# One even head turned by a transposing transfer, and the second layer reading its input where it lies

## Chip, cores and metric

The kernel runs on one core of one Trainium2 chip. The metric is the device time of the program in microseconds (us), as the median of several runs. Engines are named TensorE (PE in the profile, with its weight loads as PEld), VectorE (DVE), ScalarE (ACT), GpSimd (POOL) and SyncE (SP, whose queue issues all transfers).

## The reference

Two graph attention layers run one after the other on 32 graphs of 256 nodes with 256 features. Each is followed by a residual sum and a layer norm.

```python
def _L0_gnn_ref(x, graph_mask, gamma, beta, w_qkv, w_out, b_out):   # 8 heads of 64
    h = (x - mu) * rsqrt(var + 1e-05) * gamma + beta
    q, k, v = split(h @ w_qkv.T, 3)
    scores = einsum('bihd,bjhd->bhij', q, k) * 64 ** -0.5
    scores = where((graph_mask | eye)[:, None], scores, -1e9)
    out = einsum('bhij,bjhd->bihd', softmax(scores), v)
    return out @ w_out.T + b_out
def _L1_gnn_ref(x, adjacency_mask, Wq, Wk, Wv, Wo, bo):             # 4 heads of 64
    ...   # the same without the inner norm and the diagonal
x = _layernorm(x + _L0_gnn_ref(x, adj, ...))
x = _layernorm(x + _L1_gnn_ref(x, adj, ...))
```

## The kernel before

Every float32 product is made of float16 products. An operand is split into a high part (ScalarE casts it) and a low part (the rest, by VectorE or GpSimd), and TensorE sums high by high, high by low and low by high. So each value that goes into a product costs a turn on ScalarE and one on VectorE or GpSimd.

The work goes graph by graph: all 32 graphs of the first layer, then all 32 of the second. `mid` holds the first layer's result for all graphs in on-chip memory. Before the change, the second layer copies each graph out of `mid` twice by transfers: into `x_in` (input of the projections) and into `x_res` (residual).

Each engine has its queue written out by hand in a function `iteration(it)`, once for an even and once for an odd graph inside a hardware loop, and unrolled for the first four and the last few graphs of a layer. The engines meet through semaphores only. Heads go in pairs: the first layer has four pairs per graph, the second two. For each pair:

- TensorE makes the scores (`scores`, 12 products into the two `score_ps` banks of the pair's turn).
- VectorE masks them and takes row extremes (`mask_pair`, four tiles), and ScalarE takes exponentials into `prob` (`exponentials`, two per head).
- The probabilities must be turned (transposed) before they meet the values. The odd head is split first (`odd_high` on ScalarE, `odd_low` on VectorE or, for the pairs in `POOL_ODD`, on GpSimd) and then turned by one transposing transfer into `oddT`. The even head is turned by TensorE (`transpose_even`, line 1144, four transposes into the single bank `probT_ps`) and then split out of it (`even_high` line 777, `even_low` line 967).
- TensorE multiplies by the values (`values`, 24 short products into the single bank `value_ps`); VectorE inverts the sums and scales the result (`invert_sums`, `normalise_pair`).

Between these stand the chunks of a plan (`works` on TensorE, `high_parts` on ScalarE, `low_parts` on VectorE): the query/key projections of the next graph (QK, one per pair), value projections (V) and the output product of the graph two before (OUT_BEGIN and OUT). They alternate between the two banks `work_ps`, so a chunk may begin only when VectorE has read the chunk two before it (`work_read`).

`pairs_back(it, p, lag)` names the pair that lies `lag` pairs back. TensorE's order for each pair p was: scores of p, turn of p-1, values of p-2, chunks 2p and 2p+1.

At the start SyncE's queue loads all weights of both layers, one after the other, before it goes over the graphs.

Of the kernel before, what the change touches and what calls it, by code (L numbers as in the profile page):

```python
# [32 lines left out]
P = 128  # L33
# [18 lines left out]
PEEL = 4  # L52
POOL_ODD = ((1, 3), (0,))
# [43 lines left out]
class Graph:  # L97
# [22 lines left out]

    def halves(self, half):

        return self.n * (2 - self.layer.index) + GRAPHS * self.layer.index + half
# [41 lines left out]
def pairs_back(it, p, lag):  # L165

    if p >= lag:
        return Graph(it, 0), p - lag
    last = Graph(it, -1)
    return last, p - lag + last.layer.pairs  # L170
# [34 lines left out]
def slot_chunks(it, slot):  # L205

    return chunks(it, slot) if slot >= 0 else chunks(it.before(), it.before().layer.heads + slot)
# [21 lines left out]
def build(nc, x, adj, gamma, beta, wqkv0, wo0, bo0, wq1, wk1, wv1, wo1, bo1, out):  # L229
    with ExitStack() as ctx:  # L230
# [40 lines left out]
        oddT = [sb(f"oddT{turn}", [P, 2, NT, NT, P], F16) for turn in range(2)]  # L271
        inv_sum = sb("inv_sum", [P, 2, NT, 2])
# [64 lines left out]
        odd_loaded = [sem(f"odd_loaded{turn}") for turn in range(2)]  # L337
        values_done = sem("values_done")
# [29 lines left out]
        def of_values(array, ly):  # L368
# [4 lines left out]
                  for p in range(LAYER0.pairs)]  # L373
# [3 lines left out]
                   (weights1_loaded, (2 * ET + 2) * DMA, stage1, w1.w_hi[:, :, :], w1.w_lo[:, :, :]),  # L377
# [4 lines left out]
                       (1, 1): pieces[OUT_PIECE + 1:OUT_PIECE + 2], (2, 1): pieces[OUT_PIECE + 2:]}  # L382
# [32 lines left out]
        def by_chunk(tile):  # L415
            return tile[:, :, :].rearrange("p t (e n) -> p t e n", n=P)
# [5 lines left out]
        def _(sp):  # L422
            by_row = "(c p) n -> p c n"

            def load_input(g):

                if not g.live:
                    return
                if g.layer is LAYER0:
                    if due(g.n - 1):  # L430
                        sp.wait_ge(x_normed, g.n - 1)
                    src = nodes_of(x, g)
                else:
                    if g.after(-2).layer is LAYER1:
                        sp.wait_ge(h_lo_done, g.n - 1)
                    else:
                        sp.wait_ge(x_normed, g.n - 1)
                    if g.it.fixed and g.index < GRAPHS:
                        sp.wait_ge(stored[g.par], DMA * (g.index // 2 + 1))
                    src = mid_of(g)  # L440
                sp.dma_start(x_in[g.par][:, :, :], src).then_inc(x_loaded[g.par], DMA)
# [10 lines left out]
            def load_residual(g):  # L452

                if not g.live:
# [3 lines left out]
                src = nodes_of(x, g) if g.layer is LAYER0 else mid_of(g)  # L458
# [752 lines left out]
```

## Time and profile before

| | us |
|---|---|
| Median of 3 runs | 972.55 |
| Lowest and highest | 971.17, 972.58 |
| The profiled execution | 971.31 |
| Its span, first to last instruction | 969.6 |
| TensorE, VectorE, ScalarE, GpSimd busy | 917.7, 865.6, 840.0, 721.7 |

The page gives sums over the span. What the argument needs is finer: the order in time of the weight loads (PEld), since each product loads its weights just ahead of itself and the start of a load tells when TensorE has come to that step. The distance from one start to the next on an engine is called a turn below; it is shorter than the busy time of the instruction where instructions overlap in the pipeline.

### The profile page before, as it was taken

Reading aid. Unit: us, or ns where it says so; the run is one execution under the profiler, and the core shown is the slowest. Engines: PE = TensorE matmul, PEld = TensorE weight load, DVE = VectorE, ACT = ScalarE, POOL = GpSimd, SP = SyncE. Lnnn points to the kernel's source line nnn. Section 1 sums busy time; section 2 is a strip of 40 time slices with the busy share of each in tenths; the row PEclk is TensorE's granted clock in tenths of the full one; section 3 lists DMA queues with packets and bytes.
Section 4 is the critical chain, followed back from the end, with each engine's and each line's share of the span. In section 5 each row is a group of like instructions: output and inputs, shape, how many; then the busy total and the mean of one; then the engine's idle time right before and its main releaser. Section 6 shows DMA issues by size and latency. Waiting matters only on the chain. (4 is left out here: it accounts for less than half of the span.)

```text
span 969.6 us, 36863 instructions
## 1 busy us (share of the span) xinstructions
PE 917.7 (95%) x11904; PEld 718.3 (74%) x11904; DVE 865.6 (89%) x2952; ACT 840.0 (87%) x1801; POOL 721.7 (74%) x875
## 2 busy tenths in 40 slices
PE   1899999999999999999999999999999999999983
PEld 1667777777777777777777777778788888888772
DVE  3789999999999999999999999888899999999983
ACT  3788998899889989988998898888899999999883
POOL 5567777777777777777777776587787878788763
PEclk9999999999999999999999999999999999999996
DMA  7357776666666666666666677789888888888884
GB/s 200 70 120 147 140 145 138 146 137 142 142 140 144 136 150 133 143 140 147 136 143 143 140 153 138 150 161 196 184 190 208 192 201 200 197 200 194 185 169 100
DMA packets 434231, 151.22 MB, mean 156 GB/s; under 512 B 392449, under 2 KB 421633, under 8 KB 434177
## 3 DMA queue, kind: packets, MB, share of 16 engines
q1 hardware_dynamic: 434176, 150.53, 72.1%
q8 instruction: 30, 0.49, 0.2%
q14 instruction: 25, 0.20, 0.1%
HBM read 24.64 MB, written 8.39 MB: 34 GB/s over the span
## 5 line engine op out<-in xcount | busy, mean ns | idle before, releaser
L989 DVE CUSTOM_DVE_ANT_0 score_ps<-score_ps,mask 128x256 f32<-128x256 f32 x768 | 302.9, 457 | 49.1 <-PE score_ps L1129 42.2
L798 ACT ACTIVATE prob<-score_ps,low_max 128x256 f32<-128x256 f32 x768 | 306.5, 475 | 4.3 <-DVE low_max L989 4.0
L1055 PE MATMUL work_ps<-hT,w_hi 128*128 128x256 f16 x1536 | 262.1, 275 | 22.5 <-DMA hT<-h_split 20.4
L1055 PE MATMUL work_ps<-hT,w_lo 128*128 128x256 f16 x768 | 210.8, 274 | 0.0
L1055 PEld LDWEIGHTS work_ps<-hT,w_hi 128*128 128x128 f16 x1536 | 141.5, 98 | 43.5 <-issue 21.7
L777 ACT ACTIVATE probT_hi<-probT_ps 128x512 f16<-128x512 f32 x192 | 114.6, 597 | 63.8 <-PE probT_ps L1144 59.0
L650 POOL TENSOR_TENSOR prob_split<-prob,prob_split 128x512 f16<-128x512 f32 x96 | 111.5, 1162 | 60.2 <-ACT prob_split L786 60.2
L1055 PE MATMUL work_ps<-wo_hi,attnT 128*128 128x256 f16 x768 | 142.6, 274 | 10.0 <-DMA attnT<-attn_split 6.6
L909 DVE SCALAR_TENSOR_TENSOR qk_lo<-work_ps,qk_hi 128x512 f16<-128x512 f32 x192 | 131.6, 686 | 14.1 <-ACT qk_hi L733 13.1
L733 ACT ACTIVATE qk_hi<-work_ps 128x512 f16<-128x512 f32 x192 | 116.2, 605 | 26.7 <-PE work_ps L1055 26.7
L634 POOL TENSOR_TENSOR attn_split<-attn,attn_split 128x512 f16<-128x512 f32 x96 | 113.6, 1184 | 29.6 <-ACT attn_split L768 29.4
L1055 PE MATMUL work_ps<-w_hi,hT 128*128 128x512 f16 (+1 forms) x512 | 133.8, 326 | 0.0
L1144 PE MATMUL probT_ps<-ident,prob 128*128 128x128 f32 x768 | 125.8, 286 | 4.5 <-DVE probT_lo L967 3.7
L967 DVE TENSOR_TENSOR probT_lo<-probT_ps,probT_hi 128x512 f16<-128x512 f32 x192 | 126.8, 660 | 0.4 <-ACT probT_hi L777 0.4
L661 POOL TENSOR_SCALAR mask<-adj_in 128x512 f32<-128x512 uint8 x64 | 124.3, 1941 | 0.0
L786 ACT ACTIVATE prob_split<-prob 128x512 f16<-128x512 f32 x192 | 122.8, 640 | 1.1
L1144 PEld LDWEIGHTS probT_ps<-ident,prob 128*128 128x128 f32 x768 | 80.5, 140 | 44.9 <-issue 41.5
L989 DVE DVE_READ_ACCUMULATOR2_ANT low_max<- 128x1 f32 x768 | 108.8, 142 | 0.0
L1129 PE MATMUL score_ps<-qk_hi 64*128 64x256 f16 x768 | 106.6, 274 | 0.0
L1055 PE MATMUL work_ps<-wo_lo,attnT 128*128 128x256 f16 x384 | 105.3, 274 | 0.0
L1129 PE MATMUL score_ps<-qk_lo,qk_hi 64*128 64x256 f16 x768 | 104.6, 269 | 0.0
L1129 PE MATMUL score_ps<-qk_hi,qk_lo 64*128 64x256 f16 x768 | 104.6, 269 | 0.0
(65 smaller groups left out, 2480.3 us busy)
## 6 DMA issues: line engine op xcount, KB each, us to landing
x_in<-in_x SPq DMA_DIRECT2D x32, 256.0 KB, 2.9
x_res<-in_x SPq DMA_DIRECT2D x32, 256.0 KB, 2.8
mid<-y_out SPq DMA_DIRECT2D x32, 256.0 KB, 2.5
x_in<-mid SPq DMA_DIRECT2D x32, 256.0 KB, 2.5
x_res<-mid SPq DMA_DIRECT2D x32, 256.0 KB, 2.5
out<-y_out SPq DMA_DIRECT2D x32, 256.0 KB, 2.5
adj_in<-in_adj SPq DMA_DIRECT2D x64, 64.0 KB, 2.1
oddT<-prob_split SPq DMA_TRANSPOSE x192, 3.3
```

Source lines behind the costliest of these rows:

```text
L634: nc.gpsimd.tensor_tensor(attn_split[b][:, :, 1, :], attn[b][:, :, :], attn_split[b][:, :, 0, :], ALU.subtract).then_inc(attn_lo_done, 1)
L661: nc.gpsimd.tensor_scalar(mask[g.par][:, :, :], adj_in[g.par][:, :, :], BIG, BIG, ALU.mult, ALU.subtract).then_inc(mask_raw if g.layer is ...
L733: e = nc.scalar.activation(qk_hi[:, qk_place(g, c.index), :], ps[:, :], ACT.Copy, scale=1 / WSCALE)
L777: nc.scalar.activation(probT_hi[p % 2][:, :, :], in_two(probT_ps), ACT.Copy).then_inc(probT_hi_done, 1)
L786: nc.scalar.activation(prob_split[p % 2][:, 0], prob[p % 2][1][:, :, :], ACT.Copy).then_inc(odd_hi_done, 1)
L798: e = nc.scalar.activation(prob[p % 2][b][:, qt, :], score_ps[p % 2][b][:, qt * NODES:(qt + 1) * NODES], ACT.Exp, bias=low_max[:, p % 2, b ...
L909: e = nc.vector.scalar_tensor_tensor(out=qk_lo[:, qk_place(g, c.index), :], in0=ps[:, :], scalar=1 / WSCALE, in1=qk_hi[:, qk_place(g, c.in ...
L967: nc.vector.tensor_tensor(probT_lo[p % 2][:, :, :], in_two(probT_ps), probT_hi[p % 2][:, :, :], ALU.subtract).then_inc(probT_lo_done, 1)
L989: e = nc.vector.tensor_tensor_reduce(sc, sc, mask[g.par][:, qt, :], -SCALE, BIG, ALU.add, ALU.min, low_max[:, p % 2, b, qt:qt + 1])
L1055: m = nc.tensor.matmul(dst, a, b, start=n == 0, stop=n == len(mms) - 1)
L1129: m = nc.tensor.matmul(score_ps[p % 2][b][:, qt * NODES:(qt + 1) * NODES], q[rows, at, qt * P:(qt + 1) * P], k[rows, at, NODES:], start=n ...
L1144: m = nc.tensor.transpose(probT_ps[:, at:at + P], prob[p % 2][0][:, qt, kt * P:(kt + 1) * P], ident[:, :])
```

## The change

Three things are changed together.

1. In the first layer the even head of pair 3 (`MOVED`) is no longer turned by TensorE. ScalarE casts its high part out of `prob` (`moved_high`), VectorE subtracts (`moved_low`), SyncE turns both by one transposing transfer into `evenT`, and `values` reads from there.
2. The second layer reads `mid` where it lies: `load_input` and `load_residual` issue no transfer for it, `split_input` and `add_bias` take `mid_of(g)` as their source.
3. The order on all five engines is written anew. The first layer is written in halves of two pairs; the second layer's TensorE takes both scores first. The loads of the second layer's weights go behind the first graph's input (`load_late`), and their splitting is cut in four pieces within graph 0.

```diff
+MOVED = ((3,), ())
@@ SyncE
 def load_input(g):
-    if not g.live:
-        return
...
-        src = mid_of(g)
-    sp.dma_start(x_in[g.par][:, :, :], src).then_inc(x_loaded[g.par], DMA)
+    if not g.live or g.layer is LAYER1:
+        return
...
+def transpose_even(g, p):
+    if not g.live or not g.moved(p):
+        return
+    sp.wait_ge(even_lo_done, g.n + 1)
...
+    sp.dma_start_transpose(evenT[...], even_split[...]).then_inc(even_loaded, DMA)
@@ GpSimd, add_bias
+    if g.layer is LAYER0:
+        pool.wait_ge(res_loaded[g.par], DMA * (g.turn + 1))
+        source = x_res[g.par][:, :, :]
+    else:
+        pool.wait_ge(work_read, through(OUT, 0, g.after(-2)))
+        wait_for_mid(pool, g)
+        source = mid_of(g)
@@ ScalarE
+def moved_high(g, p):
+    act.wait_ge(probs, g.head(2 * p) + 1)
...
+    nc.scalar.activation(even_split[:, 0], prob[p % 2][0][:, :, :], ACT.Copy).then_inc(even_hi_done, 1)
@@ VectorE
+def moved_low(g, p):
+    dve.wait_ge(even_hi_done, g.n + 1)
+    nc.vector.tensor_tensor(even_split[:, 1], prob[p % 2][0][:, :, :], even_split[:, 0],
+                            ALU.subtract).then_inc(even_lo_done, 1)
@@ TensorE, iteration
-for p in range(it.layer.pairs):
-    scores(Graph(it, 0), p)
-    transpose_even(*pairs_back(it, p, 1))
-    values(*pairs_back(it, p, 2))
-    works(it, 2 * p)
-    works(it, 2 * p + 1)
+if it.layer is LAYER0:
+    for p in (0, 2):
+        scores(Graph(it, 0), p)
+        transpose_even(*pairs_back(it, p + 1, 2))
+        values(*pairs_back(it, p, 2))
+        works(it, 2 * p)
+        scores(Graph(it, 0), p + 1)
+        transpose_even(Graph(it, 0), p)
+        works(it, 2 * p + 1)
+        works(it, 2 * p + 2)
+        values(*pairs_back(it, p + 1, 2))
+        works(it, 2 * p + 3)
+else:
+    p = 0
+    scores(Graph(it, 0), p)
+    scores(Graph(it, 0), p + 1)
+    transpose_even(*pairs_back(it, p + 1, 2))
+    works(it, 2 * p)
+    values(*pairs_back(it, p, 2))
+    works(it, 2 * p + 1)
+    transpose_even(Graph(it, 0), p)
+    works(it, 2 * p + 2)
+    values(*pairs_back(it, p + 1, 2))
+    works(it, 2 * p + 3)
```

TensorE, first layer, in the loop, from the last scores product of pair 0 on. `prob10` is the even head of the pair before, which is pair 3 of the graph before; `probT_hi0` is the turned even head of pair 2. Before:

```order
L1129 MATMUL score_ps01<-qk_hi,qk_lo 128x256
L1138 ISA
L1140 ISA
L1144 MATMUL probT_ps<-ident,prob10 128x128 x4
L1154 ISA
L1156 REGISTER_ALU
L1168 MATMUL value_ps<-v_hi1,probT_hi0 128x65
L1169 MATMUL value_ps<-v_lo1,probT_hi0 128x64
```

And now:

```order
L1222 MATMUL score_ps01<-qk_hi,qk_lo 128x256
L1249 ISA
L1250 ISA
L1252 ISA
L1266 MATMUL value_ps<-v_hi1,probT_hi0 128x65
L1267 MATMUL value_ps<-v_lo1,probT_hi0 128x64
```

The four transposes of line 1144 are gone from this place and stand nowhere else for this pair; the values follow the scores directly.

VectorE, second layer, in the loop, from the residual sum to the masking of pair 1 (`score_ps10`). `probT_lo1` is the low part of the even head of pair 1 of the graph before. Before:

```order
L926 SCALAR_TENSOR_TENSOR y1<-work_ps0,x_res1 128x512
L891 BN_STATS y_stats_parts<-y1 128x6 x2
L1000 REGISTER_ALU
L1001 RECIPROCAL inv_sum<-value_ps 128x4
L967 TENSOR_TENSOR probT_lo1<-probT_ps,probT_hi1 128x512
L897 REGISTER_ALU
L901 BN_AGGR y_stats_mv<-y_stats_parts 128x2 x2
L1008 REGISTER_ALU
L1013 TENSOR_TENSOR attn1<-value_ps,inv_sum 128x2x128
L907 ISA
L909 SCALAR_TENSOR_TENSOR qk_lo<-work_ps1,qk_hi 128x512
L984 REGISTER_ALU
```

And now:

```order
L962 BN_STATS y_stats_parts<-y1 128x6 x2
L1079 REGISTER_ALU
L1080 RECIPROCAL inv_sum<-value_ps 128x4
L978 ISA
L980 SCALAR_TENSOR_TENSOR qk_lo<-work_ps1,qk_hi 128x512
L1045 ISA
L1046 TENSOR_TENSOR probT_lo1<-probT_ps,probT_hi1 128x512
L968 REGISTER_ALU
L972 BN_AGGR y_stats_mv<-y_stats_parts 128x2 x2
L1087 REGISTER_ALU
L1092 TENSOR_TENSOR attn1<-value_ps,inv_sum 128x2x128
L1063 REGISTER_ALU
```

The low part of the first projection chunk (`qk_lo`) now comes ahead of `probT_lo1` and `attn1`; all of them still stand between the inversion and the masking of pair 1.

ScalarE at the very start. `w_hi0` are pieces of the first layer's weights, `h_split0` is the first graph's normalised input. Before:

```order
L743 ACT_TABLE_LOAD
L743 ACTIVATE normed<-x_in0,x_stats_nmr,x_stats_rstd 128x256 x2
L836 ACTIVATE w_hi0<-mid 128x2x256 x4
L757 ACTIVATE h_split0<-h_in 128x2x2x128
L836 ACTIVATE w_hi0<-mid 128x2x512
```

And now:

```order
L793 ACT_TABLE_LOAD
L793 ACTIVATE normed<-x_in0,x_stats_nmr,x_stats_rstd 128x256 x2
L807 ACTIVATE h_split0<-h_in 128x2x2x128
L899 ACTIVATE w_hi0<-mid 128x2x256 x4
L899 ACTIVATE w_hi0<-mid 128x2x512
```

The first graph's input now goes ahead of the four weight pieces.

## Rows read from the trace of the kernel before

**Rows 1.** The page, part 1: busy us, share of the span, instructions.
```profile
PE 917.7 (95%) x11904; PEld 718.3 (74%) x11904; DVE 865.6 (89%) x2952; ACT 840.0 (87%) x1801; POOL 721.7 (74%) x875
```

**Rows 2.** Busy time by stretch: length, PE, PEld, DVE, ACT, POOL, clock, DMA, GB/s.
```profile
295.56:333.58 38.02, 37.74 (x489) 28.88 (x488) 35.21 (x122) 34.40 (x75) 29.16 (x36) 1.00 0.66 141
706.66:907.64 200.98, 200.69 (x2689) 165.25 (x2690) 192.57 (x652) 184.42 (x400) 163.33 (x190) 1.00 0.86 199
```

**Rows 3.** Timeline, weight loads, first layer: start, length, engine, line, work, idle before.
```profile
314.63 0.10 PEld L1129 LDWEIGHTS score_ps<-qk_hi 64*128 64x128 f16 x2 [0.42 <-issue]
315.39 0.42 PEld L1144 LDWEIGHTS probT_ps<-ident,prob 128*128 128x128 f32 x4 [0.21 <-issue]
315.78 0.10 PEld L1168 LDWEIGHTS value_ps<-v_hi,probT_hi 128*128 128x128 f16 x1
...
319.52 0.10 PEld L1129 LDWEIGHTS score_ps<-qk_hi 64*128 64x128 f16 x2 [0.21 <-DVE v_lo L914]
...
324.21 0.10 PEld L1129 LDWEIGHTS score_ps<-qk_hi 64*128 64x128 f16 x2 [0.21 <-issue]
```

**Rows 4.** Timeline of the same graph, where the output product begins.
```profile
317.19 0.69 DVE L914 SCALAR_TENSOR_TENSOR v_lo<-work_ps,v_hi 128x512 f16<-128x512 f32 x1
318.09 0.10 PEld L1055 LDWEIGHTS work_ps<-wo_hi,attnT 128*128 128x128 f16 x1 [0.53 <-issue]
```

**Rows 5.** Groups by line and shape: busy us, mean ns, idle before.
```profile
L650 POOL TENSOR_TENSOR prob_split<-prob,prob_split 128x512 f16<-128x512 f32 x96 | 111.5, 1162 | 60.2 <-ACT prob_split L786 60.2
L975 DVE TENSOR_TENSOR prob_split<-prob,prob_split 128x512 f16<-128x512 f32 x96 | 69.0, 719 | 0.6 <-ACT prob_split L786 0.6
L901 DVE BATCH_NORM_AGGREGATE y_stats_mv<-y_stats_parts 128x2 f32<-128x6 f32 x128 | 15.6, 163 | 4.4
```

**Rows 6.** The page, part 6: a transfer, its count, and median us from issue to landing.
```profile
oddT<-prob_split SPq DMA_TRANSPOSE x192, 3.3
```

**Rows 7.** Timeline of the start, to the first weight load of TensorE.
```profile
9.11 1.26 POOL L617 TENSOR_TENSOR h_in<-scaled,beta_b 128x512 f32<-128x512 f32 x1
...
10.86 2.19 ACT L836 ACTIVATE w_hi<-mid 128x512 f16<-128x512 f32 x4 [3.23 <-DMA mid<-in_wqkv]
...
12.95 0.61 ACT L757 ACTIVATE h_split<-h_in 128x512 f16<-128x512 f32 x1
...
15.14 1.36 SPq L471 DMA_TRANSPOSE hT<-h_split  x1
...
19.83 0.14 PEld L1055 LDWEIGHTS work_ps<-hT,w_hi 128*128 128x128 f16 x2 [19.83 <-issue]
```

**Rows 8.** Timeline, weight loads: where the scores of graphs 1, 2, 3 and 4 begin.
```profile
46.72 0.10 PEld L1129 LDWEIGHTS score_ps<-qk_hi 64*128 64x128 f16 x2 [0.42 <-issue]
...
66.82 0.10 PEld L1129 LDWEIGHTS score_ps<-qk_hi 64*128 64x128 f16 x2 [0.42 <-issue]
...
86.57 0.10 PEld L1129 LDWEIGHTS score_ps<-qk_hi 64*128 64x128 f16 x2 [0.42 <-issue]
...
105.34 0.10 PEld L1129 LDWEIGHTS score_ps<-qk_hi 64*128 64x128 f16 x2 [0.42 <-issue]
```

**Rows 9.** Timeline, weight loads, second layer: output product and scores of pair 0.
```profile
724.41 0.10 PEld L1055 LDWEIGHTS work_ps<-wo_hi,attnT 128*128 128x128 f16 x1 [0.33 <-DMA attnT<-attn_split]
725.83 0.10 PEld L1129 LDWEIGHTS score_ps<-qk_hi 64*128 64x128 f16 x2 [0.21 <-issue]
...
733.85 0.10 PEld L1055 LDWEIGHTS work_ps<-wo_hi,attnT 128*128 128x128 f16 x1
735.28 0.10 PEld L1129 LDWEIGHTS score_ps<-qk_hi 64*128 64x128 f16 x2 [0.21 <-issue]
```

**Rows 10.** Timeline, VectorE, second layer, from the masking of pair 1 on.
```profile
731.62 0.43 DVE L989 CUSTOM_DVE_ANT_0 score_ps<-score_ps,mask 128x256 f32<-128x256 f32 x1
...
733.11 0.69 DVE L909 SCALAR_TENSOR_TENSOR qk_lo<-work_ps,qk_hi 128x512 f16<-128x512 f32 x1
733.71 0.17 DVE L1001 RECIPROCAL inv_sum<-value_ps 128x4 f32<-128x4 f32 x1
733.80 0.66 DVE L967 TENSOR_TENSOR probT_lo<-probT_ps,probT_hi 128x512 f16<-128x512 f32 x1
734.38 0.41 DVE L1013 TENSOR_TENSOR attn<-value_ps,inv_sum 128x256 f32<-128x256 f32 x1
734.71 0.69 DVE L914 SCALAR_TENSOR_TENSOR v_lo<-work_ps,v_hi 128x512 f16<-128x512 f32 x1
```

More of the change, by code:

```diff
@@ L119, in pair_turn, with moved, turned @@
         return self.n * (self.layer.pairs // 2) + self.layer.head_base // 4 + p // 2
+    def moved(self, p):
+        return p in MOVED[self.layer.index]
+    def turned(self, p):
+        each, base = self.layer.pairs - len(MOVED[self.layer.index]), self.layer.index * GRAPHS * (LAYER0.pairs - len(MOVED[0]))
+        return (self.n - self.layer.first) * each + base + sum(q not in MOVED[self.layer.index] for q in range(p))
     def halves(self, half):
@@ L165, in pairs_back, with pairs_back_from @@
 def pairs_back(it, p, lag):
[L167 to L170, printed above, removed]
+    g, p = Graph(it, 0), p - lag
+    while p < 0:
+        g = Graph(it, g.t - 1)
+        p += g.layer.pairs
+    return g, p
+def pairs_back_from(g, p, lag):
+    p -= lag
+    while p < 0:
+        g = g.after(-1)
+        p += g.layer.pairs
+    return g, p
 def finished_graph(it):
@@ L205, in slot_chunks @@
 def slot_chunks(it, slot):
-    return chunks(it, slot) if slot >= 0 else chunks(it.before(), it.before().layer.heads + slot)
+    while slot < 0:
+        it = it.before()
+        slot += it.layer.heads
+    return chunks(it, slot)
 def due(count):
@@ L452, in load_residual @@
             def load_residual(g):
-                if not g.live:
+                if not g.live or g.layer is LAYER1:
                     return
@@ L1030, in iteration @@
                             input_statistics(Graph(it, 3))
                         split_weights(it, p)
-                        normalise_pair(*older)
+                        split_weights(it, p + 1)
                 else:
-                    for p in range(it.layer.pairs):
-                        now, before, older = (Graph(it, 0), p), pairs_back(it, p, 1), pairs_back(it, p, 2)
+                    p = 0
+                    if Graph(it, -1).layer is LAYER1:
+                        normalise_pair(*pairs_back(it, p + 1, 4))
@@ L1162, in values @@
                         for kt in range(NT):
-                            if b:
+                            if g.moved(p) and not b:
+                                p_hi, p_lo = evenT[:, 0, qt, kt, :], evenT[:, 1, qt, kt, :]
+                            elif b:
                                 p_hi, p_lo = oddT[turn][:, 0, qt, kt, :], oddT[turn][:, 1, qt, kt, :]
```

289 lines of the change are left out of this document (168 added, 121 removed).

## The prediction

> **What bounds the kernel now.** I read the sums of the page first: TensorE is busy 95% of the span and VectorE 89% [rows 1]. Then the same by stretch: two graphs of the first layer take 38.02 us with TensorE busy 37.74 and VectorE 35.21; 21 graphs of the second take 200.98, or 9.57 each, with VectorE busy 192.57, which is 96% [rows 2]. The clock is granted in full there. So TensorE sets the pace, and VectorE is close behind, closer in the second layer. A busy TensorE may still hide waits, so I read the starts of its weight loads. In the first layer a pair takes 4.69 us (319.52 to 324.21), except pair 0 with 4.89 (314.63 to 319.52) [rows 3]. Two graphs of four such pairs would be 37.52; they take 38.02, so 0.25 per graph is lost somewhere around pair 0. The reader should see where: the output product begins 0.90 after VectorE began the low part of V, the chunk that was in its bank [rows 4]. TensorE waits there.
>
> In the second layer the graph from 725.83 to 735.28 takes 9.45. Its output product begins 0.74 after VectorE began the low part of the second projection chunk (733.11 to 733.85), and that low part stands behind the masking of pair 1 [rows 9, 10]. In the graph before it the output product came 0.33 later, for the transfer of `attnT` [rows 9]. The second layer is thus bound by a loop through VectorE and, in every other graph, by a transfer.
>
> **The turn taken from TensorE.** The four transposes take 0.39 (315.39 to 315.78), with 0.21 idle ahead of them [rows 3]. The values that follow will have an idle stretch of their own, so I count 0.39, with 0.60 as the far end. 32 graphs by 0.39 is **12.5 us**, up to 19.2. What takes its place: ScalarE casts from `prob` instead of `probT_ps`, at an equal size; VectorE's subtraction becomes one of the L975 kind with 0.719 instead of the 0.66 of L967 [rows 5, 10]: 0.06 more, on an engine with (38.02 - 35.21) / 2 = 1.4 idle per graph, of which 0.8 is left if a graph shrinks by 0.6. The new transfer needs 3.3 to land [rows 6]. It is ready at the end of VectorE's graph, and the values of that pair come only after the first scores, the values of pair 2, three chunks, the second scores and one turn of the next graph, over 6 us later. On SyncE it stands ahead of the store and of the odd transfer of pair 3; that odd head waits for GpSimd's masks and its subtraction anyway. I price these at nothing.
>
> **The wait at the output product.** OUT_BEGIN now comes behind the second scores and a turn, more than 1 us later than before, while the low part of V keeps its place behind the first mask. The 0.25 per graph can go. Part of it is the loop itself: lags of 0.90 in it against 0.74 for the wait in the second layer. I take 0.15 for the 24 looped graphs: **3.6 us**, ends 0 and 6.
>
> I then laid VectorE's, ScalarE's and TensorE's new orders of the first layer beside each other with these turns. A mask turn of four tiles is 1.49 and a low part 0.60 (731.62 to 733.11 to 733.71) [rows 10]. TensorE stays in front nowhere by less than about 0.3 us. The tightest place is the last chunk (V of the next graph): its bank is read by the low part of QK 2, which stands behind the mask of pair 3. That mask can start about 5.35 after the scores of pair 2 began; the low part then begins at 6.84, TensorE may go at 7.6, and it comes at 7.9.
>
> **The start.** The first input is ready at 10.37, but ScalarE does four weight pieces first and casts it at 12.95; the transfer goes out at 15.14 and TensorE starts at 19.83, 4.69 after it [rows 7]. Now the cast comes at 10.4, the transfer 2.19 later at 12.6, and TensorE starts 3.3 to 4.7 after that, 15.9 to 17.3. The weight pieces shift by only 0.5. I take 16.5: **3.3 us** gained, ends 1 and 4. Graphs 1 and 2 took 20.10 and 19.75 against 18.77 for graph 3 [rows 8]; the second layer's weights were split there. Their work now falls into graph 0, which has no output product. Of those 2.3 us I take **1 us**, ends 0 and 2.3.
>
> **The second layer.** The two copies out of `mid` leave the DMA queues (0.86 of them busy now [rows 2]), and the wait of 0.33 in every other graph should go; alone that would give 9.45 per graph. But the order makes a new loop. TensorE from the first scores: 0.76, 0.76, turn 0.39, a projection chunk 1.3, values 0.8, so 4.0. Some 0.2 later VectorE inverts (0.09), does the first low part (0.60), the even low part (0.58), an aggregation (0.16 [rows 5]), the scaling (0.33) and the mask (1.49). The second low part begins at 7.45, the output product 0.74 later at 8.19, and it takes 1.43: **9.62 per graph** [rows 3, 9, 10]. Against 9.57 that is +0.05 by 32, **1.5 us lost**. Ends: 9.40 (TensorE's own turns) is -5.5; a lag of 0.90 as in the first layer is 9.78, +6.5.
>
> **Sum.** -12.5 - 3.6 - 3.3 - 1.0 + 1.5 = -18.9. The profiled execution took 971.31, 1.2 under the median of 972.55. From the median, **953.7 us**.
>
> **A rule that speaks against the change.** L975 reads two on-chip operands and takes 0.719 on average, while GpSimd's subtractions take 1.16 [rows 5]; half a blocked GpSimd instruction on each would show as 0.58 more, and it doesn't. The Trainium skill (SBUF — State Buffer, section "SBUF: two separate sides") says that a VectorE instruction with two SBUF inputs and a GpSimd instruction that reads SBUF exclude each other for the whole instruction; the removed L967 had one operand in PSUM. By that rule the moved subtraction could cost up to a whole GpSimd turn; the trace so far disagrees with that size.
>
> **The rivals.**
> - *VectorE blocked by GpSimd at the moved subtraction*: 1.16 more per graph on VectorE against 0.8 of slack, so 0.4 by 32 is 13 back, 966 us. The L975 mean speaks against it. Chance 0.04. (It is the rule above at its full size.)
> - *VectorE eats half the gain*: the slack of 0.3 in the first layer and the second layer's loop both turn out about 0.15 and 0.16 tighter; 32 by 0.31 is 10 back, 963 us. For it: VectorE 96% busy in the second layer. Chance 0.18.
> - *More than I count*: the far ends of the turn (0.50 instead of 0.39, 3.5 more), of the wait (2.4) and the second layer at 9.5 (3.8) give 944 us. Chance 0.15.
> - *Slower: the last chunk of the first layer waits for VectorE.* If ScalarE (34.40 busy of 38.02 [rows 2]) is late with the high part of QK 2 or the mask of pair 3 is late, TensorE stands before the last chunk, and the scores of the next graph, which feed VectorE, come later still. The gain is gone from 0.59 per graph on (18.9 by 32), which is 0.9 of lateness over the slack of 0.3. At a whole mask turn (1.49) the wait is 1.19: 38 us, 992 us. Against it: VectorE has 0.8 spare per graph. Chance 0.06.
> - *The turn is only exchanged for a wait on `evenT`*: if the transfer lands late by as much as the turn took, 12.5 stays, and with the second layer at its upper end (5 more) the time is 971.2, no change. More than 6 us against 3.3 speaks against it. Chance 0.02.
>
> **How the numbers follow.** The forecast has 0.55, with 948 to 959 for itself from the ends of its terms, which won't all fall on one side. The range must leave out no more than 0.2: it takes in most of both neighbours, **943 to 965**. A difference under about 0.2% (2 us) could not be told from none. Faster: 0.55 + 0.04 + 0.18 + 0.15 = 0.92; same 0.02; slower 0.06.
>
> **What would show it.** In the new profile the first layer's graph should take 18.4 us in the loop, with no turn ahead of the values of pair 2 and no wait named before the last chunk; line 1144's successor has 640 transposes instead of 768. TensorE should start at 16.5. In the second layer the output product should begin some 0.74 after the second low part begins, with a graph at 9.6. The forecast is wrong if TensorE shows idle stretches before chunks in the first layer, or if the second layer's graph is above 9.8.

## The result, and the profile after

| | before | after |
|---|---|---|
| Median (4 runs each, side by side) | 972.57 us | 955.67 us |
| Lowest and highest | 971.17, 972.7 | 953.72, 956.87 |
| Ratio, with its 95% interval | | 0.983 (0.9816 to 0.9844) |
| Span of the profiled execution | 969.6 us | 953.8 us |

The changed kernel is faster by 1.7%, or 16.9 us; the forecast was 953.7. The sum came out, but two of its terms did not, and they offset each other. The page's first part, to be set beside [rows 1]:

```profile
PE 896.6 (94%) x11776; PEld 714.9 (75%) x11776; DVE 868.5 (91%) x2954; ACT 841.6 (88%) x1803; POOL 735.5 (77%) x875
```

TensorE's busy time fell by 21.1 us, as much as that of its transposes (125.8 to 104.7), and the span by only 15.8. The two can't be compared directly: four transposes are 0.66 of that busy sum per graph, but put the values off by only 0.39 (315.39 to 315.78 in [rows 3]). To find where the time went, I read the start of the first scores load of each graph in both traces:

| scores of graph k begin | before | after | gained so far |
|---|---|---|---|
| 0 | 28.31 | 24.68 | 3.63 |
| 4 | 105.34 | 99.61 | 5.73 |
| 8 | 181.32 | 175.64 | 5.68 |
| 28 | 561.95 | 545.75 | 16.20 |
| 32, first of the second layer | 634.64 | 619.01 | 15.63 |
| 60 | 907.64 | 893.33 | 14.31 |
| end of the span | 969.6 | 953.8 | 15.8 |

So the gain has two sources only: the stretch up to graph 4, with 5.73, and the looped graphs 8 to 28, with 10.52 in 20 graphs, or 0.53 each. The graphs at both ends of the loop (4 to 8, its first passes, and 28 to 32, written out behind it) gain nothing or lose a little. The second layer hardly changes.

**The loop of the first layer.** Busy time by stretch for two graphs of the first layer and for 20 of the second, the same columns as [rows 2]:

```profile
323.71:360.70 36.99, 36.60 (x481) 28.37 (x480) 34.87 (x123) 34.31 (x75) 29.23 (x36) 1.00 0.74 159
701.11:893.33 192.22, 188.44 (x2561) 161.03 (x2560) 183.81 (x621) 176.30 (x380) 166.47 (x180) 1.00 0.69 143
```

Two graphs now take 36.99 instead of 38.07 (295.51 to 333.58; the stretch of 38.02 in [rows 2] begins 0.05 behind the scores). They are not alike. The weight loads, first of the graph at 323.71, then of the one at 342.46 (columns as in [rows 3]):

```profile
323.71 0.10 PEld L1222 LDWEIGHTS score_ps<-qk_hi 64*128 64x128 f16 x2 [0.42 <-issue]
...
324.47 0.10 PEld L1266 LDWEIGHTS value_ps<-v_hi,probT_hi 128*128 128x128 f16 x1 [0.21 <-issue]
...
326.59 0.10 PEld L1222 LDWEIGHTS score_ps<-qk_hi 64*128 64x128 f16 x2 [0.42 <-issue]
...
327.81 0.42 PEld L1237 LDWEIGHTS probT_ps<-ident,prob 128*128 128x128 f32 x4 [0.67 <-issue]
```

```profile
342.46 0.10 PEld L1222 LDWEIGHTS score_ps<-qk_hi 64*128 64x128 f16 x2 [0.42 <-issue]
343.22 0.10 PEld L1266 LDWEIGHTS value_ps<-v_hi,probT_hi 128*128 128x128 f16 x1 [0.21 <-issue]
...
345.34 0.10 PEld L1222 LDWEIGHTS score_ps<-qk_hi 64*128 64x128 f16 x2 [0.42 <-issue]
346.10 0.42 PEld L1237 LDWEIGHTS probT_ps<-ident,prob 128*128 128x128 f32 x4 [0.21 <-issue]
```

In both graphs the values follow the scores of pair 0 directly, as the change wants, and nothing waits at the output product any more. But from the scores of pair 1 to the turn of pair 0 it is 0.76 in the second graph (345.34 to 346.10) and 1.22 in the first (326.59 to 327.81). The first graph takes 18.75 (323.71 to 342.46), the second 18.24 (to 360.70). The turn needs the probabilities of pair 0, these need their mask, and VectorE comes to it late. Its timeline in the first graph:

```profile
323.57 0.68 DVE L1038 TENSOR_TENSOR even_split<-prob,even_split 128x512 f16<-128x512 f32 x1
324.17 0.74 DVE L962 BATCH_NORM_STATS2 x_stats_parts<-x_in 128x6 f32<-128x256 f32 x2
325.05 0.25 DVE L972 BATCH_NORM_AGGREGATE x_stats_mv<-x_stats_parts 128x2 f32<-128x6 f32 x2
325.86 0.43 DVE L1068 CUSTOM_DVE_ANT_0 score_ps<-score_ps,mask 128x256 f32<-128x256 f32 x1 [0.55 <-issue]
```

The first mask begins 2.15 after the scores (323.71 to 325.86), behind the moved subtraction, the input's statistics and 0.55 of issue at the place where the hardware loop goes round. The gap of 0.55 comes at the start of each pass of the hardware loop, which holds two graphs. In the odd graphs it is 0.13, and the mask begins 1.72 after the scores. There is nothing to spare even so: in graph 4 the mask begins at 1.80, and the turn of pair 0 already comes 0.11 late.

One engine further on ScalarE waits for the same masks, 1.48 and 0.98 by turns. In the page that is 39.4 us, all of it in the first layer, against 4.0 before (the first line is from before, the second from after):

```profile
L798 ACT ACTIVATE prob<-score_ps,low_max 128x256 f32<-128x256 f32 x768 | 306.5, 475 | 4.3 <-DVE low_max L989 4.0
L861 ACT ACTIVATE prob<-score_ps,low_max 128x256 f32<-128x256 f32 x768 | 312.7, 477 | 40.8 <-DVE low_max L1068 39.4
```

**The ends of the loop.** TensorE waits before the values of pair 3, here in graph 4; SyncE's queue above it, the loads below:

```profile
101.56 0.59 SPq L548 DMA_DIRECT2D mid<-y_out  x1
102.33 1.29 SPq L524 DMA_TRANSPOSE oddT<-prob_split  x1
...
107.50 0.20 PE L1266 MATMUL value_ps<-v_hi,evenT 128*128 128x65 f16 x1 [0.83 <-DMA oddT<-prob_split]
107.50 0.10 PEld L1266 LDWEIGHTS value_ps<-v_hi,evenT 128*128 128x128 f16 x1 [1.11 <-issue]
```

It is not `evenT` that is late but the odd head's transfer of the same pair, which stands behind the store (L548). It was issued at 102.33 and used 5.2 later. Over all transfers of `oddT` the landing (least, median, most) is:

```profile
DMA to landing us min/median/max: 3.0/3.1/5.7
```

Five graphs wait there: 4 and 5, the loop's first pass, by 1.11 and 1.45, and 28 to 30 by 0.98, 1.80 and 0.35: 5.7 us.

**The start.** To be set beside [rows 7]:

```profile
10.34 0.63 ACT L807 ACTIVATE h_split<-h_in 128x512 f16<-128x512 f32 x1 [2.78 <-POOL h_in L661]
...
12.30 1.34 SPq L496 DMA_TRANSPOSE hT<-h_split  x1
...
15.56 0.14 PEld L1148 LDWEIGHTS work_ps<-hT,w_hi 128*128 128x128 f16 x2 [15.56 <-issue]
```

The cast comes 2.6 sooner, the transfer 2.8, TensorE 4.27. Of the 4.27, 3.63 are left at the scores of graph 0. The second layer's weights still cost something: graph 1 takes 19.83 (20.10 before), for VectorE splits the last two pieces at 44.44 and 45.80, ahead of its first mask. Graph 2 takes 18.26 instead of 19.74.

**The second layer.** Output product and scores, as in [rows 9], and VectorE's second low part:

```profile
775.85 0.68 DVE L980 SCALAR_TENSOR_TENSOR qk_lo<-work_ps,qk_hi 128x512 f16<-128x512 f32 x1
```

```profile
768.42 0.10 PEld L1222 LDWEIGHTS score_ps<-qk_hi 64*128 64x128 f16 x2 [0.21 <-issue]
...
776.58 0.10 PEld L1148 LDWEIGHTS work_ps<-wo_hi,attnT 128*128 128x128 f16 x1
778.00 0.10 PEld L1222 LDWEIGHTS score_ps<-qk_hi 64*128 64x128 f16 x2 [0.21 <-issue]
```

The second low part begins 7.43 after the scores (forecast 7.45), the output product 0.73 later (0.74), and 20 graphs take 192.22, or 9.61 each (9.62).

### The profile page after: what moved, and what is told of

It reads as the page before. It is cut to its first block and busy times, and to the rows that moved or that the text cites. A ratio compares the mean times of both kernels' runs of the same rounds, so it can differ in the third digit from the quotient of the medians.

```text
span 953.8 us, 36881 instructions
## 1 busy us (share of the span) xinstructions
PE 896.6 (94%) x11776; PEld 714.9 (75%) x11776; DVE 868.5 (91%) x2954; ACT 841.6 (88%) x1803; POOL 735.5 (77%) x875
## 5 line engine op out<-in xcount | busy, mean ns | idle before, releaser
L861 ACT ACTIVATE prob<-score_ps,low_max 128x256 f32<-128x256 f32 x768 | 312.7, 477 | 40.8 <-DVE low_max L1068 39.4
L1068 DVE CUSTOM_DVE_ANT_0 score_ps<-score_ps,mask 128x256 f32<-128x256 f32 x768 | 302.3, 456 | 12.1 <-issue 7.8
L1148 PEld LDWEIGHTS work_ps<-hT,w_hi 128*128 128x128 f16 x1536 | 144.8, 99 | 32.5 <-issue 15.8
L1148 PE MATMUL work_ps<-wo_hi,attnT 128*128 128x256 f16 x768 | 138.6, 275 | 7.4 <-DMA attnT<-attn_split 7.4
L783 ACT ACTIVATE qk_hi<-work_ps 128x512 f16<-128x512 f32 x192 | 113.6, 592 | 10.4 <-PE work_ps L1148 8.9
L1237 PE MATMUL probT_ps<-ident,prob 128*128 128x128 f32 x640 | 104.7, 286 | 16.8 <-DVE probT_lo L1046 10.9
L1046 DVE TENSOR_TENSOR probT_lo<-probT_ps,probT_hi 128x512 f16<-128x512 f32 x160 | 109.2, 683 | 0.0
L1237 PEld LDWEIGHTS probT_ps<-ident,prob 128*128 128x128 f32 x640 | 67.4, 141 | 53.0 <-issue 34.3
L836 ACT ACTIVATE probT_hi<-probT_ps 128x512 f16<-128x512 f32 x160 | 95.1, 594 | 12.4 <-PE probT_ps L1237 12.3
```

What stands on the lines that cost most here:

```text
L783: e = nc.scalar.activation(qk_hi[:, qk_place(g, c.index), :], ps[:, :], ACT.Copy, scale=1 / WSCALE)
L861: e = nc.scalar.activation(prob[p % 2][b][:, qt, :], score_ps[p % 2][b][:, qt * NODES:(qt + 1) * NODES], ACT.Exp, bias=low_max[:, p % 2, b ...
L1046: nc.vector.tensor_tensor(probT_lo[p % 2][:, :, :], in_two(probT_ps), probT_hi[p % 2][:, :, :], ALU.subtract).then_inc(probT_lo_done, 1)
L1068: e = nc.vector.tensor_tensor_reduce(sc, sc, mask[g.par][:, qt, :], -SCALE, BIG, ALU.add, ALU.min, low_max[:, p % 2, b, qt:qt + 1])
L1148: m = nc.tensor.matmul(dst, a, b, start=n == 0, stop=n == len(mms) - 1)
L1237: m = nc.tensor.transpose(probT_ps[:, at:at + P], prob[p % 2][0][:, qt, kt * P:(kt + 1) * P], ident[:, :])
```

## The experiments

Twelve kernels follow, ordered by the question. Unless said otherwise an edit is to the changed kernel (955.67 us), and each ratio is to the kernel before, timed side by side with it. A step per graph is taken in each trace from the scores of graph 8 to those of graph 28 (first layer) or from graph 40 to graph 60 (second).

### 1. All heads turned on TensorE, in the new order

```diff
-MOVED = ((3,), ())
+MOVED = ((), ())
```

> The changed kernel with no moved head (MOVED empty): TensorE turns all four even heads of the first layer again, the new order and the reading in place stay. Theory A (the turn is worth its own length on TensorE in every graph): 32 x 0.39 = 12.5 us slower than the changed kernel's 955.7, so 968. Theory B (in the changed kernel's loop TensorE already waits 0.5 in every second graph before the turn of pair 0 for VectorE's late mask, and the added turn only fills part of that wait): 0.39 in one graph of two and near 0 in the other, 0.2 x 32 = 6 us slower, 962.

Measured: 959.58 us, ratio to before 0.9882 (0.9862 to 0.9902). The first layer's graph takes 18.74 (374.85 / 20), against 18.51 with the head moved and 19.03 before. So of the 0.53 per graph the order alone gives 0.29, and the moved head 0.24. All graphs of this kernel are alike at 18.74, and the two kinds of the changed kernel are 18.24 and 18.75. The moved head is therefore worth 0.50 in a graph whose first mask is in time, and nothing in a graph where the turn of pair 0 then waits. Over the span it is 3.7 us (957.5 against 953.8), over the ratios some 5. That is less than theory B's 6, and far from theory A's 12.5.

### 2. The moved head in the old order

The edit is to the kernel before: the table, its casts, the transfer and `values` reading `evenT` as in the change, and on VectorE:

```diff
+MOVED = ((3,), ())
@@ VectorE, iteration
     low_parts(it, 2 * p - 2)
+    moved_low(*before)
     odd_low(*before)
...
     mask_pair(*now)
```

> The kernel before with the moved even head alone (pair 3 of the first layer by cast, subtraction and transfer into evenT), its order, copies and start unchanged; on SyncE the new transfer goes ahead of the odd one of pair 3. Theory A (in the old order TensorE waits almost nowhere in the first layer, so the turn is worth its length): 32 x 0.39 = 12.5 us faster than before, 960. Theory B (in the old order too, VectorE or the transfer takes back part of it; the odd head of pair 3 goes out 1.3 later and has 4.2 until its use): half or less of it, 966 or slower.

Measured: 1022.82 us, ratio 1.0518 (1.0483 to 1.0552), 50 us slower than the kernel before. The graph takes 20.60. The timeline of two graphs shows the moved subtraction (L1017) beside GpSimd's odd one (L686):

```profile
357.96 1.16 POOL L686 TENSOR_TENSOR prob_split<-prob,prob_split 128x512 f16<-128x512 f32 x1 [1.02 <-ACT prob_split L831]
358.34 1.33 DVE L1017 TENSOR_TENSOR even_split<-prob,even_split 128x512 f16<-128x512 f32 x1
...
361.97 0.10 PEld L1115 LDWEIGHTS work_ps<-wo_hi,attnT 128*128 128x128 f16 x1 [2.40 <-issue]
...
378.60 1.16 POOL L686 TENSOR_TENSOR prob_split<-prob,prob_split 128x512 f16<-128x512 f32 x1 [1.02 <-ACT prob_split L831]
378.82 1.48 DVE L1017 TENSOR_TENSOR even_split<-prob,even_split 128x512 f16<-128x512 f32 x1
```

In the changed kernel the same instruction takes 0.68. Here it takes 1.33 when it begins 0.38 behind GpSimd's, and 1.48 when it begins 0.22 behind. Both times it ends 0.54 to 0.55 after GpSimd's instruction does (359.12 and 359.67; 379.76 and 380.30). So it is in 29 of the 32 graphs, however far behind it begins (0.22 to 0.53). In the last three it begins 0.48 to 0.57 ahead of GpSimd's, and takes 0.68 to 0.69. TensorE then stands 2.24 or 2.40 by turns before the output product, where it stood 0.53 or 0.68 in the kernel before.

### 3. The same, with the subtraction out of GpSimd's way

```diff
@@ VectorE, iteration
     low_parts(it, 2 * p - 2)
-    moved_low(*before)
...
     split_weights(it, p)
+    moved_low(*now)
     normalise_pair(*older)
```

The subtraction now stands at the end of the pass of pair 3, ahead of the scaling, and no longer between the low parts and the first mask.

> The old order with the moved head, as in the run at 1022.8 us, but the moved head's subtraction on VectorE stands at the end of VectorE's part for pair 3, ahead of the scaling by 1/sum and of the low part before the first mask, instead of behind them. There it would begin some 0.6 us before GpSimd's odd subtraction of 1.16 us, not 0.2 us after it. Theory A (the two instructions exclude each other, and that made the subtraction 1.35 us long instead of 0.68): it takes 0.68 to 0.75, the first mask starts about 0.8 us sooner, and 24 to 28 graphs by 0.8 give 19 to 22 us back: 1001 to 1004 us. Theory B (the subtraction's place ahead of the first mask is what costs, whatever its length): its mean stays at 1.2 or more or the time stays at 1018 us or more.

Measured: 994.79 us, ratio 1.0239 (1.0222 to 1.0256): 28 us are back, more than the 19 to 22 expected. The subtraction now begins 0.57 ahead of GpSimd's and is hardly held up, 0.69 in place of 1.33 and 1.48:

```profile
363.31 0.69 DVE L1017 TENSOR_TENSOR even_split<-prob,even_split 128x512 f16<-128x512 f32 x1
363.88 1.16 POOL L686 TENSOR_TENSOR prob_split<-prob,prob_split 128x512 f16<-128x512 f32 x1 [1.01 <-ACT prob_split L831]
...
364.39 0.10 PEld L1232 LDWEIGHTS value_ps<-v_hi,probT_hi 128*128 128x128 f16 x1 [0.80 <-DVE attn L1071]
...
366.34 0.69 DVE L964 SCALAR_TENSOR_TENSOR v_lo<-work_ps,v_hi 128x512 f16<-128x512 f32 x1
367.08 0.10 PEld L1114 LDWEIGHTS work_ps<-wo_hi,attnT 128*128 128x128 f16 x1 [0.99 <-DVE v_lo L964]
```

The graph falls to 19.61, but no lower. TensorE still waits 0.99 or 1.15 by turns before the output product, for the low part of V: one more instruction stands ahead of the first mask, and the output product comes right behind the first chunk. It also waits 0.80 before the values of pair 2, 0.21 in experiment 2, for the scaling that now stands behind the subtraction. So the edit changed the place as well as the length. The length alone is 0.64 to 0.79 per graph, 20 to 25 of the 28 us if each graph paid it in full; the rest is not taken apart. In the old order, moving the head alone costs 23 us even without the collision. In the new one it gains 4 (experiment 1).

### 4. The statistics out of the way of the first mask

```diff
@@ VectorE, first layer
+                        if p == 0 and not (it.fixed and it.j <= 0):
+                            input_statistics(Graph(it, 2))
...
-                        if p == (0 if it.fixed and it.j == FIRST_J else 2):
+                        if p == 0 and it.fixed and it.j == FIRST_J:
                             input_statistics(Graph(it, 3))
```

> The changed kernel with VectorE's statistics of a coming input (0.9 us) taken from the end of each first-layer graph, just ahead of the first mask, to behind the scaling in the next graph's first half, where VectorE stands idle 0.53 for ScalarE. Theory A (VectorE reaches the first mask late, and the 0.5 us wait before TensorE's turn of pair 0 in every second graph follows from it): the wait goes, about 0.25 x 24 = 6 us faster, 950. Theory B (VectorE is simply full in this layer, or ScalarE's normalisation then comes later by as much): no change, 955 to 957.

Measured: 960.61 us, ratio 0.9885 (0.986 to 0.991), slower than either theory had it. The wait before the turn of pair 0 is gone in every graph, so the late mask was its cause. The graph is still longer, 18.65, for TensorE now waits further back, for VectorE's scaling of the pair before:

```profile
338.05 0.10 PEld L1270 LDWEIGHTS value_ps<-v_hi,probT_hi 128*128 128x128 f16 x1 [0.54 <-DVE attn L1092]
```

3 us of the loss are at the start, where this edit puts the statistics of graph 2 ahead of graph 0's low parts; that part is a fault of the edit. What remains says that this other place isn't free either; VectorE is busy 34.87 of 36.99.

### 5. The store behind the odd head's transfer

```diff
@@ SyncE, first layer
                             transpose_even(Graph(it, 0), p + 1)
-                            store(finished_graph(it))
...
                         transpose_odd(Graph(it, 0), p + 1)
+                        if p == 2:
+                            store(finished_graph(it))
```

> The changed kernel with SyncE's store of a finished graph behind the odd transfer of pair 3 instead of ahead of it, in the first layer. Theory A (the waits before the values of pair 3 in graphs 4, 5 and 28 to 30, 5.7 us in all, come from the odd transfer's late issue): it goes out 0.6 earlier and each of five waits shrinks by that, 3 us faster, 953. Theory B (these transfers land late for another reason, over 5 us after issue against 3.1 typical, so they shrink by less or wander): within 1.5 us of 955.7.

Measured: 951.31 us, ratio 0.9785 (0.9769 to 0.9802), below the changed kernel's interval. The loop is the same to 0.01 (370.11 for 20 graphs), while graphs 4 to 8 take 74.11 instead of 76.03, and 28 to 31 take 55.24 instead of 57.62. The waits before the values of pair 3 are gone in graphs 4, 5, 28 and 29; 0.56 and 0.72 are left in the two after them. The two stretches give 4.3 us; the span is only 2.7 shorter because the first four graphs of this execution were 1.8 slower (101.45 at graph 4), which kernel 11, with the same first layer, doesn't show (99.30).

How firm is that? The first layer's loop of the changed kernel ran in five traces (its own and experiments 6 to 9), the one with the late store in four (experiments 5 and 10 to 12):

| | store ahead | store behind |
|---|---|---|
| graphs 4 to 8 | 74.84 to 76.03 | 73.70 to 74.11 |
| odd transfer of pair 3 in graph 5, issue to landing | 3.90 to 4.93 | 3.07 to 3.09 |
| graphs 28 to 31 | 55.54 to 58.15 | 55.24 to 56.80 |

So the gain in the loop's first passes is shown. It comes less from the earlier issue, which is 0.24 to 0.35 and not the 0.6 of theory A, than from a landing 0.8 to 1.9 sooner. Behind the loop the two columns overlap: kernel 11 waits 0.78 and 0.84 in graphs 28 and 29 again, and part of the 4.3 is luck of this pair of executions. The ratios (0.9785 here and 0.9777 in kernel 11, against 0.983) still put the whole at 4.4 and 5.2 us. Why a transfer behind the store lands later was not found.

### 6. The weight pieces ahead of the first cast again

```diff
@@ ScalarE, the first graph's pass
-                        if p == 2:
+                        late = it.fixed and it.j == -2
+                        if p == 2 and not late:
...
+                        if p == 2 and late:
+                            split_input(Graph(it, 2))
```

> The changed kernel with the first graph's input cast behind the four weight pieces on ScalarE at the start, as in the kernel before; the second layer's weights still load late. Theory A (the cast's place set TensorE's start): the first weight load comes 2.2 to 2.6 later, at 17.8 to 18.2 us instead of 15.56, and the total with it, 958. Rival (the start is set by how fast the weights land, or the delay is absorbed by the waits of graphs 0 to 2): first load at 15.6 to 16.5 or total within 1 us of 955.7.

Measured: 958.8 us, ratio 0.9852 (0.9831 to 0.9874). The cast comes at 12.95, the transfer at 15.16, and TensorE's first load at 18.45 instead of 15.56.

### 7. The weight loads first again

```diff
@@ SyncE
-                if it.fixed and it.j == -2:
-                    load_late()
...
+            load_late()
             over_graphs(sp, iteration)
```

> The changed kernel with one edit: the loads of biases, second layer's and output weights (load_late) go out ahead of all graphs, as before the change, and not in graph 0. Theory A: they only take DMA time from the first input, and the start is later by 0.5 to 1.5 us: 956.5 to 958 us. Theory B: the start is set by ScalarE's order alone and nothing changes (955.7 within 0.5).

Measured: 960.22 us, ratio 0.9882 (0.9866 to 0.9899). Both theories were too low. The cast is at 10.39, as early as in the changed kernel, but:

```profile
13.39 0.67 SPq L476 DMA_DIRECT2D adj_in<-in_adj  x1
14.20 2.24 SPq L496 DMA_TRANSPOSE hT<-h_split  x1
```

SyncE is issuing weights and the adjacency until 14.06, takes 2.24 to issue the transfer, and TensorE begins at 19.70, 5.5 behind it. That is 0.13 sooner than in the kernel before. Hence neither half of the start's edit is worth what the other leaves: the early cast alone gives 0.13, the late loads alone 1.4 (experiment 6), both 4.27.

### 8. The second layer's copies out of `mid` again

```diff
@@ SyncE, GpSimd and ScalarE, second layer
-                if not g.live or g.layer is LAYER1:
+                if not g.live:
...
-                source = h_in[:, :, :] if g.layer is LAYER0 else mid_of(g)
+                source = h_in[:, :, :] if g.layer is LAYER0 else x_in[g.par][:, :, :]
```

> The changed kernel with the second layer's two copies out of mid put back into SyncE's queue (x_in and x_res), order unchanged. Theory A (the prediction's: the second layer goes by VectorE's loop, copies only load the queues): 955.7 within 1.5 us. Theory B (attnT has only some 0.2 us to spare in the changed kernel, 3.35 from issue to use against 3.1 to land; the residual copy stands ahead of it on SyncE and costs it 0.65): the output product comes about 0.45 later in each graph, 10.05 per graph, 14 us slower, 970.

Measured: 968.41 us, ratio 0.9954 (0.9937 to 0.997). The second layer's graph takes 10.03 instead of 9.61. TensorE waits for the residual sum, for `probT_lo` and for `attnT`:

```profile
767.50 0.11 PEld L1154 LDWEIGHTS work_ps<-hT,w_hi 128*128 128x128 f16 x2 [0.27 <-DVE y L1003]
...
769.55 0.42 PEld L1243 LDWEIGHTS probT_ps<-ident,prob 128*128 128x128 f32 x4 [0.84 <-DVE probT_lo L1052]
...
772.32 0.10 PEld L1154 LDWEIGHTS work_ps<-wo_hi,attnT 128*128 128x128 f16 x1 [0.20 <-DMA attnT<-attn_split]
```

In the new order the copies cost 12.7 us by the medians, 12.1 by the ratios. Theory B had the size (10.05 per graph) but only in part the place: at `attnT` itself the wait is 0.20, and the longest is the one before the turn, 0.84 where the changed kernel has 0.47. The new order with the copies is worse in this layer than the old order with them (9.57), and reading in place makes up for just that. The old order with reading in place was not run.

### 9. Second layer: `even_low` ahead of the first projection's low part

```diff
@@ VectorE, second layer
-                    low_parts(it, 2 * p)
                     even_low(*pairs_back(it, p + 1, 2))
+                    low_parts(it, 2 * p)
```

> The changed kernel with one pair of VectorE's operations in the second layer exchanged: the even low part of the pair before goes ahead of the low part of the first projection chunk, as in the kernel before. Theory A (my loop: the output product waits for the low part of the second chunk, which stands behind the mask of pair 1, and the sum of turns ahead of it is the same): the wait of 0.38 before the turn of pair 0 goes, the graph stays at 9.61, total within 1 us of 955.7. Rival (the wait before that turn sets the pace): 0.2 to 0.38 per graph gone, 6 to 12 us faster, 944 to 950.

Measured: 959.0 us, ratio 0.9869 (0.9852 to 0.9885), 3.3 slower, which neither theory had. The graphs alternate between 9.56 and 9.98. In the trace two output products after each other wait for two different things:

```profile
814.64 0.10 PEld L1148 LDWEIGHTS work_ps<-wo_hi,attnT 128*128 128x128 f16 x1 [0.37 <-DVE qk_lo L980]
...
824.63 0.10 PEld L1148 LDWEIGHTS work_ps<-wo_hi,attnT 128*128 128x128 f16 x1 [0.80 <-DMA attnT<-attn_split]
```

The loop through the second low part holds in one graph, and the transfer of `attnT` lies just behind it as a second limit in the other.

### 10. The second layer reordered further, store last

```diff
@@ SyncE, second layer: the adjacency and residual behind attnT
-                    load_adjacency(Graph(it, 2))
-                    load_residual(Graph(it, -1))
                     if Graph(it, -2).layer is LAYER1:
                         transpose_attention(Graph(it, -2), 0)
+                    load_adjacency(Graph(it, 2))
+                    load_residual(Graph(it, -1))
@@ VectorE, second layer
-                    low_parts(it, 2 * p)
                     even_low(*pairs_back(it, p + 1, 2))
+                    low_parts(it, 2 * p)
...
-                    mask_pair(Graph(it, 0), p + 1)
                     low_parts(it, 2 * p + 1)
+                    mask_pair(Graph(it, 0), p + 1)
```

> A candidate built on the run with the late store (951.3 us, 9.61 per second-layer graph). In the second layer VectorE takes the low part of the second projection chunk ahead of the mask of pair 1, and the even low part of the pair before ahead of the low part of the first chunk; SyncE issues the transfer of attnT ahead of the adjacency load. Theory A (the output product waits for that low part because it stands behind the mask, and attnT is the next limit): both waits go, a graph takes 9.35 to 9.45 (VectorE's own turns are 9.0), 28 x 0.2 = 5 to 6 us faster, 945 to 946. Rival (the mask of pair 1 comes 0.6 later, so exponentials and odd head of pair 1 come late and TensorE waits there instead): 9.6 or more per graph, 951 or slower.

Measured: 960.05 us, ratio 0.9863 (0.9836 to 0.9891), 8.7 above the kernel of experiment 5. The second layer's graph takes 9.99. The mask of pair 1 comes later, and with it all that follows: TensorE stands before the second projection for VectorE's residual sum:

```profile
773.14 0.11 PEld L1149 LDWEIGHTS work_ps<-hT,w_hi 128*128 128x128 f16 x2 [0.55 <-DVE y L998]
```

### 11 and 12. The two parts of it, one by one

Both have the store last. Kernel 11 has SyncE's edit of experiment 10 alone; kernel 12 has it together with the edit of experiment 9.

> The changed kernel with its store last on SyncE (951.3 us) and, in the second layer, the transfer of attnT issued ahead of the adjacency and the residual; VectorE's order as in the changed kernel. Theory A: in this order the second layer is bound by the loop over the second low part (9.61 per graph), attnT is no limit, and the time stays at 951.3 within 1. Theory B: a residual that arrives later holds up VectorE's reading of y, as in the reordered run at 960.05: graph above 9.75, 955 us or more.

> The kernel of t11 with one more edit: in the second layer even_low of the last pair stands ahead of the low part of the first projection chunk on VectorE. That edit alone left one graph in two at 9.98, waiting 0.80 for attnT, and the other at 9.56. Theory A: attnT goes out sooner, its wait goes, both graphs take 9.56 to 9.60, and the time is 950 to 952. Theory B: attnT lands no sooner because its source (attn_split) is late and not its place on SyncE; the graph stays at 9.77 on average, 956 or more.

Measured: 950.17 us (0.9777, 0.9761 to 0.9794) and 953.03 us (0.9805, 0.9789 to 0.9821). Kernel 11 has a second-layer graph of 9.61, the same as ever: `attnT` is no limit in that order, and a later residual costs nothing. It is the lowest time of all, but its interval overlaps that of experiment 5. Kernel 12 comes out at 9.69 per graph, between its two theories: every second output product still waits 0.46 for `attnT`, 0.34 less than in experiment 9. So its place on SyncE was part of that wait and not all of it. The loss in experiment 10 belongs to the late mask.

## Why the prediction was right, and where its steps were not

The forecast was a gain of 18.9; the spans differ by 15.8, the medians by 16.9. It came that near because a term that was too large and one that was too small made up for each other, which is luck. By its terms, read from the spans of the kernel before, of experiment 1 and of the changed kernel (one trace each; the graphs at the loop's ends differ by 1 or 2 us from trace to trace, so the terms hold to about that):

| term | forecast | measured |
|---|---|---|
| the turn taken from TensorE | 12.5 | 3.7 |
| the wait at the output product | 3.6 | about 7, see below |
| the start, and the weights moved | 3.3 + 1.0 | about 5 |
| the second layer | -1.5 | 0 to 0.2 |
| all | 18.9 | 15.8 |

The order alone gives 12.1 (969.6 to 957.5), of which 5.7 are in by graph 4, 1.0 in graphs 4 to 8 and 5.8 in graphs 8 to 28. The 5.7 hold three or four graphs of the 0.29 that each later graph gains; that leaves 4.5 to 5 for the start and some 7 for the wait, an estimate.

**The step that failed is the turn.** It was priced at "32 graphs by 0.39", with "TensorE stays in front nowhere by less than about 0.3 us". The size in a free graph was even low: 0.50. But the margin was not there: at the turn of pair 0 it was about nothing in one looped graph and -0.46 in the other. The hand walk had no issue gap where the loop goes round (0.55 before the first mask, with all heads turned too), and the moved subtraction stands ahead of that mask. And in the graphs at the loop's ends the moved head earned nothing, for the odd transfer of pair 3 landed up to 5.7 us after its issue, where the forecast took the 3.3 of [rows 6] for granted and priced its place behind the store at nothing. Putting the store behind it gets 4 to 5 us back (experiment 5).

**The wait at the output product was sized too low.** The trace of before showed 0.25 per graph around pair 0 (0.27 without the slip in the stretch), and I took 0.15, out of caution. The order alone gave 0.29 in the loop: that row could have been believed whole. The forecast's two terms were 0.39 + 0.15 = 0.54 per graph, the measured ones 0.24 + 0.29 = 0.53: the two errors cancel in the loop, and at its ends they do not. The mean graph came out at 18.51; the text said 18.4, where its own terms give 18.47.

**The start** held: the cast at 10.34 (10.4), the transfer at 12.30 (12.6), TensorE at 15.56 (16.5). The gain at the scores of graph 0 is 3.63, against the 3.3 forecast. What the text missed is that it needs both edits: with the weight loads left in front, only 0.13 of it comes.

**The second layer** held to 0.01 per graph, and its loop is the one that was worked out: the low part's start and the output product came where forecast, and experiment 9 meets that loop in one graph of two. But the prediction priced reading in place at little. It is worth some 12 us, as the condition under which the new order doesn't lose.

**The rule.** I wrote that the trace disagreed with the size of the exclusion between VectorE and GpSimd, because a mean of 0.719 left no room for it. That was wrong. A mean over 96 instructions can't show what happens to the few that meet: 24 of them took 0.72 to 0.90, and two of these, beside GpSimd's residual sum, ended 0.55 behind it even then. In experiment 2 the moved subtraction ended 0.54 to 0.55 behind GpSimd's in 29 graphs. This is the rule of the Trainium skill (SBUF — State Buffer, section "SBUF: two separate sides"): whichever starts first has the port for the whole instruction. For GpSimd's subtraction the trace agrees. Beside GpSimd's masks it doesn't: there VectorE's subtractions began some 0.3 to 0.4 behind a mask of 1.93 and ended 0.77 ahead of its end, so they were not held up for the whole of it, and the measurement decides. In the changed kernel all 32 moved subtractions take 0.68, so the rival had no effect on its time. In the old order the collision made most subtractions 0.64 to 0.79 longer, and giving them another place was worth 28 us. The chance of 0.04 was right for this order, for a wrong reason.

**The rivals.** "VectorE eats half the gain" came nearest in mechanism, since the slack of 0.3 was not there, but not in size. That the last chunk of the first layer waits, or `evenT` itself, no row shows.

## What to carry to other kernels

Work taken off the busiest engine is worth its length only where the next wait is farther away than that. Walk the engine that is second in line through its whole cycle, with its issue gaps at the loop's end and the slowest landing of each transfer, not the median. Before a subtraction of two on-chip operands is put on VectorE, look where GpSimd's instruction beside it begins: less than one microsecond sooner made 28 us here. And an edit that gives little alone (the early cast 0.13, the late loads 1.4) may be one half of a larger gain (4.27).

## What was not expected of the hardware

- VectorE's subtraction of two on-chip operands takes 0.68, and 1.33 to 1.48 behind a GpSimd instruction of 1.16 that had begun 0.38 to 0.22 sooner. GpSimd's keeps its 1.16, but its next one, which begins while VectorE's still runs, takes 1.60 where the kernel before has 1.16 at the median (`attn_split`).
- The transfer that turns the first input takes 3.3 us from its issue to TensorE's first load when it is alone, 4.7 in the kernel before and 5.5 with the weight loads just ahead of it. Its issue then takes 2.24 instead of 1.34.
- A turning transfer lands in 3.1 at the median and in up to 5.7. In the changed kernel's trace all 18 of `oddT` above 3.7 are issued in graphs 1 to 5, 28 to 32, 35 to 37 and 60 to 63, none in the steady passes of either loop; in graph 4 the load that waited for one came 5.2 after its issue. Why they are slower there was not found.
- VectorE loses 0.55 before its first mask in every second looped graph, where its program goes round, and 0.13 in the others.
